# Third edge pass of a two-layer graph network: ScalarE instead of VectorE writes the one-hot matrices

## The chip, the core and the metric

The kernel runs on one core of one Trainium2 chip. The core has five engines that run their own instruction streams and meet only at semaphores: TensorE (PE, matmuls; PEld is its weight load), VectorE (DVE), ScalarE (ACT), GpSimd (POOL) and SyncE (SP). [...] The metric is the device time of one execution in microseconds, the median of several runs.

## The reference

6250 nodes with 256 features, 100000 directed edges sorted by target node `dst`. Two graph layers follow each other, each added to its input. Layer 0 is a graph attention (4 heads) and then a dot-product attention over the edges; layer 1, which the change concerns, is a typed attention with 8 heads and then a feed-forward block:

```python
xs_j = x_src[src]                                   # one row of 256 per edge
alpha = sum(xs_j * att_src[etype], -1) + sum(x_dst[dst] * att_dst[etype], -1)
alpha = where(alpha >= 0, alpha, 0.2 * alpha)
m = segment_max(alpha, dst)
a = exp(alpha - m[dst]);  denom = segment_sum(a, dst)
a = a / denom[dst] * edge_weight
out = segment_sum(xs_j * a, dst)                    # 8 heads of 32
```

So each of the three edge passes gathers one table row per edge, weights it, and sums the rows by target node.

## The kernel before, in words

`edge_pass` is written once and called three times, with a `Phase` named "gat", "attn" and "typed"; `ph.dot` is true in the second pass, `ph.typed` in the third. The order of work is written out by hand: each engine has a loop over *visits* `v`, in which every step has its place, and semaphores tie the loops together.

**Tiles and visits.** The edges are cut into 782 tiles of 128. POOL issues one indirect gather per tile (L274, `indirect_dma_start`), which reads 128 row numbers from SBUF (`src_by_edge`) and brings 128 rows of the table into a ring of 44 tiles. From the 12th group of four on, a group is issued when SP has raised `freed` for the group 11 before it, which SP does once the rows of that group have been scaled. SP also raises `arrived` (L264) as tiles land. The target nodes are cut into 49 blocks of 128; a visit is one tile seen against one block. Two visits are a pair `w`, 16 visits a *batch* `k`; there are 880 visits, 55 batches. A tile that spans two blocks is visited twice, so there are more visits than tiles.

**What a visit needs.** A one-hot matrix of 128 x 128 (f32) that has a one where an edge (row) belongs to a node of the block (column), and the scaled rows. PE multiplies the two into a PSUM bank (L460, `main(v)`; two visits are one sum of two f32 matmuls), and DVE adds the sum to the block's row of `acc` (L664, `add`).

**The third pass, engine by engine, in the order of one batch.**

- ACT copies the last 16 columns of every gathered row (the logit parts of the sources, `copy_tails`, L326, one instruction per pair), 35 visits ahead of its loop's `v`; each group of four visits waits for `arrived`. Once per batch it makes the exponentials (`weigh`, L335, L342, L343), after DVE's `shifted` and after the batch before is scaled. Its queue also issues the loads of tables (L285), segments and joins (L307, L308) and transposed one-hots (L293).
- PE spreads the targets' logit parts over the edges (`expand`, L427), turns logits and maxima (L438, L443, L444) and runs `main(v)`.
- DVE adds the logit parts (L516, which waits until all tails of the batch are copied, then L526, L540, L545), runs the segment maximum (L555 to L606), the shift (L613, L614), the edge weights (L620), scales the rows (`scale_rows`, L641, one instruction per pair), adds the sums (L664), and makes the one-hots (`onehots`, L629): one instruction for four visits compares an iota row with the edges' positions (`is_equal`), both operands in SBUF, and writes four of 12 slots in `m.onehots`. `main(v)` waits for it at every fourth visit.

**The second pass** makes its one-hots on ACT, two instructions per visit: `distance(v)` (L351) writes |position - iota| into one of four slots, `onehot(v)` (L359) turns it into relu(weight - weight * distance), which is the one-hot times the edge's weight, in one of eight slots; scale and bias of L359 are columns in SBUF there. `distance(v)` for odd `v` waits until the sums of visits up to `v` - 8 are done, which frees the slots.

Of the kernel before, what the change touches and what calls it, by code (L numbers as in the profile page):

```python
# [21 lines left out]
ACT = mybir.ActivationFunctionType  # L22
# [46 lines left out]
class Sems:  # L69


    def __init__(self, nc, ctx, prefix):
        self.nc, self.prefix, self.made = nc, prefix, {}
        ctx.callback(self.clear)
# [67 lines left out]
class Phase:  # L142


    def __init__(self, m, name, heads, table, width, summed, keys):
        self.name, self.H, self.R = name, heads, heads * G
        self.table, self.W, self.WS = table, width, summed
        self.keys = keys
        self.dot = name == "attn"
        self.typed = name == "typed"  # L150
        self.masked_at = {"gat": 0, "attn": 7, "typed": 0}[name]
        self.max_at = 13 if self.dot else 11
        self.X = m.big[:, 0:RING * width].rearrange("p (t w) -> p t w", w=width)
        self.twins = m.big[:, 0:RING * width].rearrange("p (t a w) -> p t a w", a=2, w=width)
        self.Y = m.big[:, RING * width:RING * width + YR * summed].rearrange("p (v w) -> p v w", w=summed)
        self.tails = 0 if self.dot else width - D
        self.tab = m.tab_of(keys)
# [4 lines left out]
VISIT_END = NBATCH * G  # L162
# [5 lines left out]
ONEHOTS = 12  # L168


def edge_pass(nc, m, dram, ph):
# [13 lines left out]
    def sum_ps(w):  # L185
        return ps[:, sum_banks[w % SB], 0:ph.WS]
# [21 lines left out]

    def onehot_at(v):

        return m.onehots[:, v % 8, :] if ph.dot else m.onehots[:, v % ONEHOTS, :]

    hot = 2 if ph.dot else HOT

# [28 lines left out]
    with ExitStack() as ctx:  # L243
        S = Sems(nc, ctx, ph.name)
        block = ctx.enter_context(nc.Block())

        def batch_at(v):

            k, g = (v + G) // G, v % G
            return k if 0 <= k < NBATCH else None, g  # L250
# [27 lines left out]
        def _(act):  # L278
# [75 lines left out]
            def onehot(v):  # L354
                k, g = divmod(v, G)
                act.wait_ge(S["distance"], v + 1)
                if v == VISIT_END - 1:
                    act.wait_ge(S["summed"], (v - 7) // 2)
                nc.scalar.activation(m.onehots[:, v % 8, :], m.dist[:, v % 4, :], ACT.Relu,  # L359
                                     scale=m.neg_weight[:, k % 2, g:g + 1], bias=m.weight[:, k % 2, g:g + 1]).then_inc(S["onehot"], 1)  # L360

# [14 lines left out]
            for v in range(-5 * G, VISIT_END):  # L376
                transfers(v)
                if ph.dot and 0 <= v + 1 < VISIT_END:
                    distance(v + 1)
                if ph.dot and v >= 0:  # L380
                    onehot(v)
                k, g = batch_at(v)
                if k is not None and g == weigh_at:
                    weigh(k)
                if ph.name == "gat" and 0 <= v // G + 3 < NBATCH:
                    if v % G == 2:
                        spacing(v // G + 3)
                    if v % G == 6:
                        transposed_onehot(v // G + 3)
                u = v + 2 * G - 1 + CHAIN_AHEAD  # L390
                if not ph.dot and 0 <= u < VISIT_END and u % 2 == 0:
                    if u % G == 0:
                        places = needs = ()
                        places, needs = places_of(ACT_ENGINE, u // 2, PAIRS), needs_of(ACT_ENGINE, u // G)
                    copy_tails(u // 2)
# [4 lines left out]
        @block.tensor  # L400
        def _(pe):
            def block_of(w, n):
                return nc.values_load_multi_w_load_instructions(
                    m.index[0:1, w:w + n], engines=[PE_ENGINE], min_val=0, max_val=NB - 1,
                    skip_runtime_bounds_check_because="visits() keeps them within the blocks")[1]

            def expand(v, blk):
                k, g = divmod(v, G)
                if g == 0:
                    if ph.name == "gat":  # L410
                        pe.wait_ge(S["onehot_t"], k + 1)
                    else:
                        pe.wait_ge(S[f"onehot_t{k % hot}"], (k // hot + 1) * 16)
                    if not ph.dot and k:
                        pe.wait_ge(S["taken"], k)
                spreading = onehot_t(k)[:, g * P:(g + 1) * P]
                if ph.dot:
                    if v % QUARTER == 0:
                        pe.wait_ge(S["arrived"], needs[g // QUARTER])
                    if v >= EB:  # L420
                        pe.wait_ge(S["dotted"], v + 1 - EB)
                    for s in range(3):
                        last = nc.tensor.matmul(ps[:, exp_banks[v % EB], 0:K], spreading, ph.tab[:, bass.ds(blk, 1), s, :].rearrange("p a k -> p (a k)"),  # L423
                                                start=(s == 0), stop=(s == 2))
                    last.then_inc(S["expanded"], 1)
                    return
                last = nc.tensor.matmul(expanded_at(g), spreading, ph.tab[:, bass.ds(blk, 1), :, :].rearrange("p a s k -> p (a s k)"), start=True, stop=True)  # L427
                if g == G - 1:
                    last.then_inc(S["expanded"], 1)

            def turn_logits(k):
                if ph.dot:
                    pe.wait_ge(S["dotted"], (k + 1) * G)
                else:
                    pe.wait_ge(S["logits"], k + 1)
                if k:
                    pe.wait_ge(S["shrink"], k)
                nc.tensor.transpose(logit_ps, logit(k), m.ident[:, :]).then_inc(S["turned"], 1)  # L438

            def turn_max(k):  # L440

                pe.wait_ge(S["growth"], k + 1)
                nc.tensor.matmul(grow_ps, m.ones[0:R, :], m.growth[0:R, 0:H], start=True, stop=True)  # L443
                nc.tensor.transpose(max_ps, m.seg_max[0:R, :], m.ident[0:R, 0:R]).then_inc(S["max_turned"], 1)  # L444

            def main(v):

                w = v // 2
                if not ph.dot and v % 4 == 0:
                    pe.wait_ge(S["onehots"], v // 4 + 1)  # L450
                if ph.dot:
                    pe.wait_ge(S["onehot"], v + 1)
                elif v % 2 == 0:
                    pe.wait_ge(S["scaled"], w + 1)
                if not ph.dot and v % G == 0:
                    pe.wait_ge(S["denominators"], v // G + 1)
                if v % 2 == 0 and w >= SB:
                    pe.wait_ge(S["added"], w + 1 - SB)
                rows = tile_at(places[v % G // 2], v, ph.WS) if ph.dot else Y[:, v % YR, :]
                last = nc.tensor.matmul(sum_ps(w), onehot_at(v), rows, start=(v % 2 == 0), stop=(v % 2 == 1))  # L460
                if v % 2:
                    last.then_inc(S["summed"], 1)

            blks = places = needs = ()
            for v in range(-2 * LEAD, VISIT_END):
                if ph.dot:
                    u = v + DOT_AHEAD + EB - 2
                    if 0 <= u < VISIT_END:
                        if u % G == 0:
                            blks, needs = block_of(u // 2, PAIRS), needs_of(PE_ENGINE, u // G)  # L470
                        expand(u, blks[u % G // 2])
                else:
                    k, g = (v + 2 * G + CHAIN_AHEAD) // G, (v + CHAIN_AHEAD) % G
                    for i in range(EXPAND_AT[g], EXPAND_AT[g + 1]) if 0 <= k < NBATCH else ():
                        if i == 0:
                            blks = block_of(k * PAIRS, PAIRS)
                        expand(k * G + i, blks[i // 2])
                if v >= 0:
                    if ph.dot and v % G == 0:
                        places = places_of(PE_ENGINE, v // 2, PAIRS)  # L480
                    main(v)
                k, g = chain_at(v)
                if k is not None:
                    if g == ph.masked_at + 1:
                        turn_logits(k)
                    if g == ph.max_at:
                        turn_max(k)

        @block.vector
        def _(dve):  # L490
# [191 lines left out]
            for v in range(-3 * G, VISIT_END + 2 * behind):  # L682
# [10 lines left out]
                    scale_rows(w + 1)  # L693
                if ph.dot and 0 <= v + DOT_AHEAD < VISIT_END:
                    dot(v + DOT_AHEAD)
                if not ph.dot and v % 4 == 2 and 0 <= v + 2 < VISIT_END:
                    onehots((v + 2) // 4)
                b, g = chain_at(v)
                for at, place, part in parts:
# [1333 lines left out]
```

## Time and profile before

| what | value |
|---|---|
| median of 3 runs | 4016.57 us (4015.43 to 4023.1) |
| the profiled execution | 4024.78 us, its span 4022.9 us |
| busy share of the span | PE 72%, PEld 52%, DVE 77%, ACT 36%, POOL 68% |
| mean granted TensorE clock | 0.859 of 2.4 GHz |

Engine lines give a group's source line, engine, operation, tiles and shapes; "idle before" is time in which the engine stood still directly ahead of such an instruction, with the releaser that ended it ("issue": nothing that the profile shows). The profiled execution took 8.2 us more than the median. The third pass lies between the barrier after the node stage ahead of it and the barrier ahead of the feed-forward stage, at about 2.56 to 3.63 ms of the span.

### The profile page before, as it was taken

The numbers are of one execution on the slowest core, as the hardware profiler recorded it, in microseconds if no ns is written. First come the engines' busy times: TensorE is split into PE (matmuls) and PEld (weight loads), VectorE is DVE, ScalarE is ACT, GpSimd is POOL, SyncE is SP. The second block draws the span as 40 slices with busy tenths as digits, with TensorE's granted clock in tenths as the row PEclk, the third lists the DMA queues.
The fourth block names the chain that finished last, engine by engine and source line by source line (L and its number), as shares of the span: only waits on it lengthen the run. The fifth ranks groups of instructions, "written<-read, shape, count | busy, mean of one in ns | idle before, by whom it ended". The sixth has DMA issues, their size and how long they took to land. (4 is left out here: it accounts for less than half of the span.)

```text
span 4022.9 us, 69913 instructions
## 1 busy us (share of the span) xinstructions
PE 2894.1 (72%) x14389; PEld 2079.2 (52%) x14389; DVE 3084.8 (77%) x9652; ACT 1447.1 (36%) x4590; POOL 2729.4 (68%) x2963
## 2 busy tenths in 40 slices
PE   5456666677776677777888878466666677777998
PEld 4334444444455455555555556334444444457998
DVE  6567777788897666677777769678888888997886
ACT  2322233233326555566666666211111111112332
POOL 3577777777750277777777735577777777755886
PEclk8677777787788889999999999778777778888999
DMA  4555555555544444454555536555555555533221
GB/s 130 161 159 162 160 162 160 171 163 172 169 113 112 139 136 137 137 142 137 142 143 143 142 94 217 166 145 145 146 147 145 150 148 151 150 104 91 73 72 50
DMA packets 290338, 561.51 MB, mean 140 GB/s; under 512 B 85318, under 2 KB 183278, under 8 KB 289998
## 3 DMA queue, kind: packets, MB, share of 16 engines
q0 software_dynamic: 115872, 326.30, 29.6%
q10 hardware_dynamic: 101462, 168.49, 13.8%
q1 hardware_dynamic: 72664, 63.00, 5.6%
q8 instruction: 115, 1.88, 0.2%
q14 instruction: 225, 1.84, 0.2%
HBM read 479.67 MB, written 77.89 MB: 139 GB/s over the span
## 5 line engine op out<-in xcount | busy, mean ns | idle before, releaser
L460 PE MATMUL psum<-big,onehots_or_distances 128*128 128x264 f32 (+2 forms) x5280 | 1836.8, 472 | 92.7 <-DVE big L641 42.8
L460 PEld LDWEIGHTS psum<-big,onehots_or_distances 128*128 128x128 f32 x5280 | 1001.1, 222 | 270.8 <-DVE big L641 68.6
L274 POOL DMA_INDIRECT big<-table_attn,src_by_edge x782 | 741.9, 949 | 439.2 <-issue 238.0
L274 POOL DMA_INDIRECT big<-table_gat,src_by_edge x782 | 782.0, 1000 | 256.5 <-issue 230.7
L274 POOL DMA_INDIRECT big<-table_typed,src_by_edge x782 | 786.1, 1005 | 249.5 <-issue 238.0
L326 ACT ACTIVATE dot_products<-big 128x8 f32 (+1 forms) x880 | 156.8, 213 | 1549.3 <-SPq L264 1456.6
L664 DVE TENSOR_TENSOR acc<-acc,psum 128x264 f32 (+2 forms) x1320 | 558.2, 423 | 101.2 <-issue 53.1
L641 DVE TENSOR_TENSOR big<-big,psum 128x512 f32<-128x512 f32 x880 | 594.0, 675 | 13.9 <-issue 4.8
L423 PE MATMUL psum<-big,onehot_t 128*128 x2640 | 451.3, 281 | 171.1 <-SPq L264 127.7
L506 DVE SCALAR_TENSOR_TENSOR dot_products<-psum,big 128x258 f32<-128x258 f32 x880 | 366.9, 420 | 194.6 <-PE psum L423 190.1
L423 PEld LDWEIGHTS psum<-big,onehot_t 128*128 128x128 bf16 x2640 | 258.1, 99 | 346.7 <-issue 224.3
L359 ACT ACTIVATE onehots_or_distances<-onehots_or_distances,weight,neg_weight 128x128 f32<-128x128 f32 x880 | 421.0, 478 | 0.0
L438 PE MATMUL psum<-ident,logit 128*64 128x128 f32 (+2 forms) x165 | 58.3, 353 | 433.8 <-DVE logit L547 222.4
L351 ACT ACTIVATE onehots_or_distances<-iota,tables 128x128 f32<-128x128 f32 x880 | 340.9, 387 | 69.0 <-PE psum L423 27.1
L629 DVE TENSOR_TENSOR onehots_or_distances<-iota,tables 128x512 f32<-128x512 f32 x440 | 299.8, 681 | 0.0
L438 PEld LDWEIGHTS psum<-ident,logit 128*64 128x64 f32 (+2 forms) x165 | 20.8, 126 | 482.1 <-DVE logit L547 245.4
L427 PEld LDWEIGHTS psum<-big 128*128 128x128 bf16 x1184 | 133.6, 120 | 212.3 <-issue 144.4
L443 PE MATMUL psum<-growth,ones 64*128 64x4 f32 (+2 forms) x330 | 68.0, 275 | 196.0 <-DVE growth L606 196.0
L1799 ACT ACTIVATE big<-psum,big 128x128 f32<-128x128 f32 x392 | 106.6, 383 | 230.9 <-PE psum L1838 230.9
L443 PEld LDWEIGHTS psum<-growth,ones 64*128 64x128 f32 (+2 forms) x330 | 53.5, 203 | 263.3 <-DVE growth L606 255.2
L1838 PEld LDWEIGHTS psum<-big 128*128 128x128 f32 x1568 | 186.5, 195 | 5.9 <-ACT big L1791 3.4
L1838 PE MATMUL psum<-big 128*128 128x128 f32 x1568 | 187.1, 279 | 2.8 <-ACT big L1791 2.8
(284 smaller groups left out, 4244.1 us busy)
## 6 DMA issues: line engine op xcount, KB each, us to landing
onehot_t<-onehots ACTq DMA_DIRECT2D x73, 512.0 KB
big<-visit_positions ACTq DMA_DIRECT2D x55, 512.0 KB
onehots<-big ACTq DMA_DIRECT2D x37, 512.0 KB
big<-onehots ACTq DMA_DIRECT2D x37, 512.0 KB
big<-in_x_dram SPq DMA_DIRECT2D x98, 128.0 KB, 2.5
big<-table_gat,src_by_edge POOLq DMA_INDIRECT x782
big<-table_attn,src_by_edge POOLq DMA_INDIRECT x782
big<-table_typed,src_by_edge POOLq DMA_INDIRECT x782
```

The source lines that it names most:

```text
L274: pool.indirect_dma_start(X[:, t % RING, :], None, ph.table, bass.IndirectOffsetOnAxis(ap=m.src[:, t:t + 1], axis=0)).then_inc(S[f"rows{t ...
L326: nc.scalar.activation(tails_at(k)[:, g:g + 2, :], twins_at(places[g // 2], D, D + T), ACT.Copy).then_inc(S["tails"], 1)
L351: nc.scalar.activation(m.dist[:, v % 4, :], m.iota[:, :], ACT.Abs, scale=-1.0, bias=column(k, 0)[:, g:g + 1]).then_inc(S["distance"], 1)
L359: nc.scalar.activation(m.onehots[:, v % 8, :], m.dist[:, v % 4, :], ACT.Relu, scale=m.neg_weight[:, k % 2, g:g + 1], bias=m.weight[:, k % ...
L423: last = nc.tensor.matmul(ps[:, exp_banks[v % EB], 0:K], spreading, ph.tab[:, bass.ds(blk, 1), s, :].rearrange("p a k -> p (a k)"), start= ...
L427: last = nc.tensor.matmul(expanded_at(g), spreading, ph.tab[:, bass.ds(blk, 1), :, :].rearrange("p a s k -> p (a s k)"), start=True, stop= ...
L460: last = nc.tensor.matmul(sum_ps(w), onehot_at(v), rows, start=(v % 2 == 0), stop=(v % 2 == 1))
L506: nc.vector.scalar_tensor_tensor(m.junk[:, v % 3, 0:K], ps[:, exp_banks[v % EB], 0:K], 1.0, tile_at(places[v % G // 2], v, K), ALU.mult, A ...
L629: nc.vector.tensor_tensor(m.onehots[:, at:at + 4, :], m.iota[:, :].unsqueeze(1).to_broadcast([P, 4, P]), column(k, 0)[:, g:g + 4].unsqueez ...
L641: nc.vector.tensor_tensor(Y[:, at:at + 2, 0:D].rearrange("p a (h c) -> p a h c", h=H), rows, row_weights[:, g:g + 2, :].unsqueeze(3).to_br ...
L664: nc.vector.tensor_tensor(row, row, sum_ps(w), ALU.add).then_inc(S["added"], 1)
L1838: last = nc.tensor.matmul(ps[:, 2 + 2 * (p % 2) + f // 4, (f % 4) * P:(f % 4 + 1) * P], w1_t[:, c, f * P:(f + 1) * P], uT[:, p % 2, c * P: ...
```

## The change

In the third pass ACT makes the one-hots, by `distance` and `onehot` as in the second pass but without weights: relu(1 - distance), with scale -1.0 as a constant and the bias a column of ones. ACT's loop makes `distance(v + 3)` and `onehot(v + 2)` at visit `v`, in front of the other steps of that visit. DVE's `onehots` is no longer called there, and PE's `main(v)` waits for `onehot` at every visit; the slots are 8 for one-hots and 4 for distances, of the same 12.

```diff
+        self.by_scalar = name != "gat"
...
-        return m.onehots[:, v % 8, :] if ph.dot else m.onehots[:, v % ONEHOTS, :]
+        return m.onehots[:, v % 8, :] if ph.by_scalar else m.onehots[:, v % ONEHOTS, :]
...
                     act.wait_ge(S["summed"], (v - 7) // 2)
+                if ph.typed:
+                    nc.scalar.activation(m.onehots[:, v % 8, :], m.dist[:, v % 4, :], ACT.Relu, scale=-1.0, bias=m.ones[:, 0:1]).then_inc(S["onehot"], 1)
+                    return
...
                 if ph.dot and v >= 0:
                     onehot(v)
+                if ph.typed and 0 <= v + 3 < VISIT_END:
+                    distance(v + 3)
+                if ph.typed and 0 <= v + 2 < VISIT_END:
+                    onehot(v + 2)
...
-                if not ph.dot and v % 4 == 0:
+                if not ph.by_scalar and v % 4 == 0:
                     pe.wait_ge(S["onehots"], v // 4 + 1)
-                if ph.dot:
+                if ph.by_scalar:
                     pe.wait_ge(S["onehot"], v + 1)
-                elif v % 2 == 0:
+                if not ph.dot and v % 2 == 0:
                     pe.wait_ge(S["scaled"], w + 1)
...
-                if not ph.dot and v % 4 == 2 and 0 <= v + 2 < VISIT_END:
+                if not ph.by_scalar and v % 4 == 2 and 0 <= v + 2 < VISIT_END:
                     onehots((v + 2) // 4)
```

The diff adds lines, so that a line of the kernel after has a number higher by 1 (L326 is L327) to 8 (L641 is L649). On ACT, around the exponentials of a batch late in the third pass, this stood before (`weigh`, then the loads of the ring places into registers, the tail copies of two pairs, and the issue of the segments' load):

```order
L342 ACTIVATE psum<-shifted 128x128
L343 ACTIVATE big<-shifted 128x16x8
L235 TENSOR_LOAD index
L241 TENSOR_LOAD index
L241 ISA x8
L326 ISA
L326 ACTIVATE dot_products<-big 128x32
L326 ISA
L326 ACTIVATE dot_products<-big 128x32
L307 DMA seg<-visit_segments 128x1x385
```

In the changed kernel the same place reads as follows; L352 is `distance`, L361 the new `onehot`:

```order
L344 ACTIVATE big<-shifted 128x16x8
L236 TENSOR_LOAD index
L242 TENSOR_LOAD index
L242 ISA x8
L327 ISA
L327 ACTIVATE dot_products<-big 128x32
L352 ACTIVATE onehots_or_distances<-iota,tables 128x128
L361 ACTIVATE onehots_or_distances<-onehots_or_distances,ones 128x128
L352 ACTIVATE onehots_or_distances<-iota,tables 128x128
L361 ACTIVATE onehots_or_distances<-onehots_or_distances,ones 128x128
L327 ISA
L327 ACTIVATE dot_products<-big 128x32
```

Two visits of one-hots have moved between any two tail copies, and so ahead of what follows on ACT's queue. On DVE, behind the logits of a batch, this stood before:

```order
L545 SCALAR_TENSOR_TENSOR logit<-dot_products 128x16x8
L629 TENSOR_TENSOR onehots_or_distances<-iota,tables 128x512
L235 TENSOR_LOAD index
L620 TENSOR_TENSOR psum<-psum,tables 128x128
L641 ISA
L641 TENSOR_TENSOR big<-big,psum 128x2x256
```

In the changed kernel:

```order
L553 SCALAR_TENSOR_TENSOR logit<-dot_products 128x16x8
L236 TENSOR_LOAD index
L628 TENSOR_TENSOR psum<-psum,tables 128x128
L649 ISA
L649 TENSOR_TENSOR big<-big,psum 128x2x256
```

The comparison is gone from its four places per batch, and nothing else moves on DVE.

## Rows read from the trace of the kernel before

**Rows 1.** Third pass: stretch, length, busy PE, PEld, DVE, ACT, POOL (instructions), clock.

```profile
2650.10:2968.90 318.80, 202.42 (x832) 133.19 (x832) 257.31 (x704) 35.15 (x178) 244.43 (x245) 0.80 0.53 146
...
3302.10:3582.20 280.10, 205.43 (x833) 136.68 (x832) 256.66 (x706) 36.14 (x176) 215.19 (x214) 0.82 0.54 148
```

**Rows 2.** Waits from 2580 to 3590 us: total, times, longest.

```profile
ACT dot_products L326 <- SPq L264: 792.9, 182, 6.5
POOL big L274 <- issue: 235.3, 772, 0.3
...
DVE dot_products L516 <- ACT dot_products L326: 108.0, 30, 11.6
...
PE psum L443 <- DVE growth L606: 88.1, 53, 2.3
```

**Rows 3.** Groups by line, the whole span: gathers of passes three and two.

```profile
L274 POOL DMA_INDIRECT big<-table_typed,src_by_edge x782 | 786.1, 1005 | 249.5 <-issue 238.0 <-POOLq L83 11.5
...
L274 POOL DMA_INDIRECT big<-table_attn,src_by_edge x782 | 741.9, 949 | 439.2 <-issue 238.0 <-POOLq L83 201.2
```

**Rows 4.** The gathers of the third pass by line: duration minimum, median, maximum.

```profile
L274 POOL DMA_INDIRECT big<-table_typed,src_by_edge x782: 942/947/1471, 2566.7 to 3589.9; - x196
```

**Rows 5.** Timeline of POOL: start, duration; a gather at 2633 and two long ones.

```profile
2633.27 0.95 POOL L274 DMA_INDIRECT big<-table_typed,src_by_edge  x1 [0.30 <-issue]
2634.52 0.95 POOL L274 DMA_INDIRECT big<-table_typed,src_by_edge  x1 [0.30 <-issue]
...
2642.02 1.46 POOL L274 DMA_INDIRECT big<-table_typed,src_by_edge  x1 [0.30 <-issue]
...
3584.54 1.26 POOL L274 DMA_INDIRECT big<-table_typed,src_by_edge  x1 [0.30 <-issue]
```

**Rows 6.** Timeline of DVE at the same moments.

```profile
2633.09 0.69 DVE L641 TENSOR_TENSOR big<-big,psum 128x512 f32<-128x512 f32 x1
...
2641.98 0.69 DVE L629 TENSOR_TENSOR onehots_or_distances<-iota,tables 128x512 f32<-128x512 f32 x1
2642.58 0.35 DVE L604 SCALAR_TENSOR_TENSOR seg_max<-seg,joined_t,with_first 128x128 f32<-128x128 f32 x1
...
3584.30 0.67 DVE L629 TENSOR_TENSOR onehots_or_distances<-iota,tables 128x512 f32<-128x512 f32 x1
```

**Rows 7.** Timeline of ACT in the second pass, one-hots back to back.

```profile
1802.78 0.39 ACT L351 ACTIVATE onehots_or_distances<-iota,tables 128x128 f32<-128x128 f32 x1
1803.07 0.48 ACT L359 ACTIVATE onehots_or_distances<-onehots_or_distances,weight,neg_weight 128x128 f32<-128x128 f32 x1
1803.46 0.39 ACT L351 ACTIVATE onehots_or_distances<-iota,tables 128x128 f32<-128x128 f32 x1
```

**Rows 8.** Timeline of ACT in the third pass, around the exponentials of a late batch.

```profile
3531.23 0.24 ACT L335 ACTIVATE psum<-psum,first_hot 128x8 f32<-128x8 f32 x1 [3.11 <-DVE big L641]
...
3533.49 0.35 ACT L326 ACTIVATE dot_products<-big 128x32 f32 x2 [1.37 <-issue]
...
3534.77 0.52 ACTq L308 DMA_DIRECT2D joins<-visit_joins  x1
```

**Rows 9.** Timeline of PE in the third pass, just after a wait of 6 us.

```profile
3009.84 1.24 PE L460 MATMUL psum<-big,onehots_or_distances 128*128 128x272 f32 x2
...
3010.98 1.25 PE L460 MATMUL psum<-big,onehots_or_distances 128*128 128x272 f32 x2
...
3016.32 0.70 PE L460 MATMUL psum<-big,onehots_or_distances 128*128 128x272 f32 x2
```

**Rows 10.** Timeline of three engines, first L516 and end of the third pass.

```profile
2589.56 0.42 DVE L516 TENSOR_TENSOR dot_products<-dot_products,psum 128x256 f32<-128x256 f32 x1 [9.58 <-ACT dot_products L326]
...
3593.39 0.35 ACT L326 ACTIVATE dot_products<-big 128x32 f32 x2 [1.22 <-SPq L264]
...
3599.17 0.41 DVE L516 TENSOR_TENSOR dot_products<-dot_products,psum 128x256 f32<-128x256 f32 x1
...
3629.22 0.44 DVE L664 TENSOR_TENSOR acc<-acc,psum 128x272 f32 x1 [0.21 <-DVE acc L664]
```

## The prediction

> **What bounds the kernel now.** Only the third edge pass is touched, so I read that pass. The chain of work that ended last does not reach it (it stays in the feed-forward stage), so I went through the busy time by stage, the waits, the groups by line and the timelines. The busy time of two stretches of 16 batches [rows 1] shows DVE as the busiest: 256.66 of 280.10 us late in the pass, 16.0 us per batch. Early in the pass a batch takes 318.80 / 16 = 19.9 us with the same DVE work, so there something else sets the pace. The waits [rows 2] say what: ACT waits 792.9 us for gathered rows to arrive, and DVE waits at L516 for ACT's tail copies in 30 of 55 batches, 108.0 us in all. Behind both stands POOL. Its gathers follow each other with a gap of 0.3 us from the first at 2566.7 to the last at 3589.9 us [rows 2, 4]: 772 of its gaps are "issue", none is a wait for a free ring place. The gathers alone thus set 1023 us, and the pass ends about 40 us after the last is issued [rows 4, 10]. DVE is close behind: late in the pass it is often just as slow as POOL.
>
> The second fact is in the gathers' own duration. In the third pass one takes 1005 ns in the mean, in the second 949 [rows 3], but the third pass's median is 947 [rows 4]: a few are long. I laid the timelines of POOL and DVE over each other. 107 gathers take over 1.1 us, the first at 2642.02 (1.46 us), the last at 3584.54 (1.26 us), and every one begins while DVE's one-hot comparison L629 runs, begun up to 0.4 us earlier: 2641.98 and 3584.30 [rows 5, 6]. L629 was under way at the start of 115 gathers, and 107 of them were long. L641, of the same size and length but with one operand in PSUM, was under way at 134 starts, and none was long (2633.09 against 2633.27). So it is this instruction that holds POOL up, by 0.3 to 0.5 us each time; together the 107 are 44.2 us over the median.
>
> **The change part by part.**
>
> *Removed: 220 comparisons on DVE.* They take 0.60 us each from start to start (2641.98 to 2642.58 [rows 6]), so 2.4 us of a batch's 16.0; DVE is left with 13.6. With them go the long gathers: 782 x (1005 - 949) ns = 44 us off the gather stream, the mean of the second pass taken as the new one, since there the same instruction runs without a comparison on DVE [rows 3]. Bounds: 0 if another DVE operation takes the comparison's place, 45 if all fall to the median. I take 44. A gather then costs 0.947 + 0.305 = 1.25 us, as 2633.27 to 2634.52 [rows 5], and a batch of 245 / 16 = 15.3 gathers 19.2 us early, of 13.4 gathers 16.75 us late [rows 1].
>
> *Added: 880 pairs of instructions on ACT.* In the second pass `distance` starts 0.29 us ahead of the next instruction and `onehot` 0.39 us [rows 7], 0.68 us a visit. The new `onehot` has the operands of `distance` (constant scale, one column as bias), so I take 0.29 for it as well: 0.58 us a visit, 9.3 us a batch. The rest of ACT's batch, now without the waits that cover it: from the exponentials to the first tail copy 2.26 us (3531.23 to 3533.49, of which 1.37 is register loading), then the segments' and joins' issue until 3535.29, another 1.8 [rows 8], six more tail copies at 0.15 to 0.18, and two short issues. That is 9.3 + 2.3 + 1.8 + 1.0 + 0.5 = about 15 us against 16.75 for the late gathers. Bounds: 0.39 + 0.39 us for a visit, nothing overlapped, makes 18.0 us; with the short issues hidden it is 14.5. I take 15: ACT fits, but with a tenth to spare.
>
> Here the Trainium skill can be weighed against the row. Its page "ScalarE: Activation LUTs" (Rules for kernel authors) says to put relu and adds on VectorE, not on ScalarE. By engine time this case agrees: 0.15 us a visit on DVE against 0.58 on ACT. By that rule alone the change adds 510 us of work to save 132. The busy rows decide otherwise, since ACT has only 36.14 us to do in 280.10 now [rows 1]. The same page (What ACT_TABLE_LOAD costs) gives about 93 ns less for each column operand that an activation doesn't have; by it the visit would cost 0.59 us, and the sum would be the same.
>
> *Moved: what ACT's queue holds up.* One-hots now stand in one queue with tail copies that wait for arrivals, 35 visits ahead. Between the second-last and the last tail copy of a batch lie two visits of one-hots, 1.2 us, and DVE's L516 waits for that last copy. If nothing covered this it would be 55 x 1.2 = 66 us. What covers it is DVE's new slack, 16.75 - 13.6 = 3.1 us a batch, and the ring: POOL needs a tile scaled only some 40 tiles (44 visits) later, while by the loops DVE is 32 to 35 visits behind the arrivals when L516 starts. PE gets a wait at each visit instead of each fourth; it sits where PE would wait for scaled rows, and ACT can make one-hots up to seven visits ahead of PE. I cost both at nothing within the batch.
>
> *The end of the pass.* Now the last tails are copied by 3593.7, but DVE reaches its L516 only at 3599.17, 5.4 us late, and then needs 30.5 us to 3629.66 [rows 10], with 8 comparisons (4.8 us) in it. After: DVE is no longer late but waits 1.2 us for the two visits on ACT (-4.2); of the 4.8 I count 4, because in the last batch ACT's 0.9 + 9.3 us of exponentials and one-hots come near DVE's 10.9; a microsecond each for ACT being behind and for PE at its lower clock comes back. Sum -6, bounds 0 and -9.
>
> *Sum.* -44 - 6 = -50 us, against the profiled execution's 4024.78: 3975. That execution lies 8.2 us over the median of the runs, so the median becomes 4016.6 - 50 = 3967 us. The stages around the pass are not touched.
>
> **The rivals.**
>
> *ACT becomes the late bound.* If a visit costs 0.78 us and a batch 18.0, the 16 late batches take 1.25 us each more than the gathers, 20 us; the gain falls to about 28: 3989 us. For it: ACT is at 90% by my sum, and its waits come in lumps of four visits. Against it: the second pass runs 0.68 us a visit in an unbroken row, with a dearer operand.
>
> *The gathers don't speed up.* Something else, such as L641 at new moments, holds them. Then only the end's few microseconds are gained: 4011 us. Against it: 134 starts under L641 without one long gather.
>
> *PE becomes the bound, slower.* PE now gets its one-hots visit by visit, and may never work long enough without a gap to hold its upper clock. After a wait of 6 us it runs at the lower level, 1.2 GHz: 1.14 us from one visit's sum to the next (3009.84 to 3010.98), where later a sum takes 0.70 instead of 1.25 [rows 9]. All 16 visits so are 18.3 us, and with the wait for L606 that stands in its row (88.1 / 53 = 1.7 [rows 2]) 20.0. The pass has 18.7 us a batch now (2589.56 to 3599.17 over 54 [rows 10]); above that the change loses, and at 20.0 it costs 54 x 1.3 = 70: 4087 us. Against it: PE falling behind has no gaps and so gets its clock back, as at 3016.32 [rows 9], and the clock is 0.80 to 0.82 with gaps of 6 us a batch [rows 1]. The Trainium skill, "TensorE: Matmul & The Clock Gate" (What's actually happening), calls the lower rate the default that only activity lifts, which is this rival's mechanism; by that rule, the rows at 3009 and 3016 agree.
>
> *DVE was the bound.* Then 220 x 0.6 = 132 us would go. Excluded: at 1.25 us each the gathers alone take 979 of the pass's 1063.
>
> **How the numbers follow.** Chances: forecast 0.77 (3955 to 3980), ACT late 0.11 (3980 to 3998), gathers unchanged 0.04, slower by PE or by a full ring 0.08. A measurement of this kernel can tell about 0.2%, 8 us, from no change; the unchanged gathers lie within that, the first two cases are faster: 0.88, 0.04, 0.08. The range takes the first case and nearly all of the second: 3955 to 3994.
>
> **What would show it.** Right: the third pass's gathers at 945 to 955 ns in the mean with gaps of 0.3 us and no wait on `freed`; first to last gather 979 us; DVE waiting at L516 in nearly every batch; ACT at some 600 us more busy time or less; L516 of the last batch within 3 us of the last tail. Wrong: gathers still over 1.2 us under some other DVE line; POOL waiting for ring places; PE waiting for `onehot` in long stretches late in the pass, or a granted clock near 0.5 in it.

## The result: 3969.4 us, and the profile after

The changed kernel takes 3969.39 us (median of 4 runs, 3965.64 to 3974.42) against 4016.0 before: a ratio of 0.9877, 95% interval 0.9861 to 0.9892. The ratio is one of means and counts the profiled execution of before too; the two medians alone give 0.9884. The profiled execution after took 3965.64 us with a span of 3963.7.

In the page's groups by line (busy us, mean ns of one, then idle time before them) the third pass's gathers now last as long as the second pass's, and a new ACT line stands beside L352:

```profile
L275 POOL DMA_INDIRECT big<-table_gat,src_by_edge x782 | 781.5, 999 | 254.5 <-issue 232.7
L275 POOL DMA_INDIRECT big<-table_typed,src_by_edge x782 | 741.7, 948 | 249.3 <-issue 237.9
L352 ACT ACTIVATE onehots_or_distances<-iota,tables 128x128 f32<-128x128 f32 x1760 | 681.8, 387 | 117.7 <-issue 42.0
...
L361 ACT ACTIVATE onehots_or_distances<-onehots_or_distances,ones 128x128 f32<-128x128 f32 x880 | 339.8, 386 | 0.0
```

Against [rows 3] the typed gather went from 1005 to 948 ns, and its gaps are still "issue". The first pass, which the change leaves alone, still has 999, 1000 before. By line, with minimum, median and maximum, and the first and last start:

```profile
L275 POOL DMA_INDIRECT big<-table_typed,src_by_edge x782: 942/946/1101, 2559.3 to 3538.0; - x196
```

The maximum of 1471 [rows 4] is gone. From first to last gather is 978.7 us, where it was 1023.2: 44.5 less.

The waits of the third pass (total, times, longest):

```profile
ACT dot_products L327 <- SPq L265: 316.1, 160, 12.5
POOL big L275 <- issue: 236.7, 777, 0.3
PEld psum L468 <- ACT onehots_or_distances L361: 220.4, 291, 4.0
DVE dot_products L524 <- ACT dot_products L327: 164.0, 53, 11.8
...
PE psum L468 <- ACT onehots_or_distances L361: 126.9, 84, 3.5
...
PE psum L451 <- DVE growth L614: 20.0, 28, 2.3
```

Read against [rows 2]: DVE now waits at its L524 (the old L516) in 53 of 55 batches instead of 30, so it has stopped being nearly the bound. ACT's waits for arrivals fell from 792.9 to 316.1 us; the new work lies in them. PE's wait for growth shrank from 88.1 to 20.0, and a new one stands beside it, for the one-hots, 126.9 us in 84 waits; it falls along the pass, from 57.5 us in the first third (up to 2900) to 27.4 in the last (from 3230). POOL has no wait for a ring place.

Two stretches, cut from one L524 to another, 17 batches early and 15 late (length; busy PE, PEld, DVE, ACT, POOL; clock):

```profile
2642.85:2966.44 323.59, 232.64 (x883) 137.67 (x884) 234.01 (x680) 197.00 (x732) 244.68 (x260) 0.78 0.54 152
3299.49:3545.27 245.78, 190.71 (x784) 119.14 (x782) 206.12 (x600) 173.11 (x649) 181.34 (x191) 0.82 0.53 152
```

Per batch DVE has 13.7 to 13.8 us, 16.0 before [rows 1]; ACT 11.5 to 11.6. The early batch takes 19.0 us, the late one 16.4.

The end of the pass, timelines of POOL, ACT and DVE (start, duration):

```profile
3537.99 0.95 POOL L275 DMA_INDIRECT big<-table_typed,src_by_edge  x1 [0.30 <-issue]
...
3543.50 0.22 ACT L327 ACTIVATE dot_products<-big 128x32 f32 x1
...
3545.27 0.41 DVE L524 TENSOR_TENSOR dot_products<-dot_products,psum 128x256 f32<-128x256 f32 x1
...
3571.40 0.44 DVE L672 TENSOR_TENSOR acc<-acc,psum 128x272 f32 x1 [0.35 <-PE psum L468]
```

From the last gather to the pass's end at 3571.84 is 33.9 us; before it was 39.8 [rows 4, 10]. The whole pass, from its first gather, takes 1012.5 us instead of 1063.0. The profiled executions differ by 59.1 us: 50.4 in the pass, 7.4 ahead of it (the first gather at 2559.3 instead of 2566.7, in stages that the change doesn't touch) and 1.3 behind it. The medians differ by 46.6.

### The profile page after: what moved, and what is told of

It is laid out like the page before. It is cut to its first block and busy times, and to the rows that moved or that the text cites. A ratio compares the mean times of both kernels' runs of the same rounds, so it can differ in the third digit from the quotient of the medians.

```text
span 3963.7 us, 71402 instructions
## 1 busy us (share of the span) xinstructions
PE 2908.2 (73%) x14389; PEld 2050.5 (52%) x14389; DVE 2959.3 (75%) x9432; ACT 1957.7 (49%) x6350; POOL 2683.6 (68%) x2963
## 3 DMA queue, kind: packets, MB, share of 16 engines
q10 hardware_dynamic: 101462, 168.49, 13.8%
## 5 line engine op out<-in xcount | busy, mean ns | idle before, releaser
L468 PE MATMUL psum<-big,onehots_or_distances 128*128 128x264 f32 (+2 forms) x5280 | 1854.7, 473 | 195.2 <-ACT onehots_or_distances L361 126.9
L468 PEld LDWEIGHTS psum<-big,onehots_or_distances 128*128 128x128 f32 x5280 | 970.5, 219 | 411.8 <-ACT onehots_or_distances L361 220.4
L275 POOL DMA_INDIRECT big<-table_typed,src_by_edge x782 | 741.7, 948 | 249.3 <-issue 237.9
L352 ACT ACTIVATE onehots_or_distances<-iota,tables 128x128 f32<-128x128 f32 x1760 | 681.8, 387 | 117.7 <-issue 42.0
L327 ACT ACTIVATE dot_products<-big 128x8 f32 (+1 forms) x880 | 175.5, 212 | 1010.0 <-SPq L265 949.8
L649 DVE TENSOR_TENSOR big<-big,psum 128x512 f32<-128x512 f32 x880 | 594.4, 676 | 14.7 <-issue 5.5
L361 ACT ACTIVATE onehots_or_distances<-onehots_or_distances,ones 128x128 f32<-128x128 f32 x880 | 339.8, 386 | 0.0
L1856 PE MATMUL psum<-big 128*128 128x256 f32 x784 | 177.2, 379 | 0.0
L435 PE MATMUL psum<-big 128*128 x1184 | 133.5, 193 | 55.9 <-issue 35.0
```

Source lines behind the costliest of these rows:

```text
L275: pool.indirect_dma_start(X[:, t % RING, :], None, ph.table, bass.IndirectOffsetOnAxis(ap=m.src[:, t:t + 1], axis=0)).then_inc(S[f"rows{t ...
L352: nc.scalar.activation(m.dist[:, v % 4, :], m.iota[:, :], ACT.Abs, scale=-1.0, bias=column(k, 0)[:, g:g + 1]).then_inc(S["distance"], 1)
L649: nc.vector.tensor_tensor(Y[:, at:at + 2, 0:D].rearrange("p a (h c) -> p a h c", h=H), rows, row_weights[:, g:g + 2, :].unsqueeze(3).to_br ...
L1856: last = nc.tensor.matmul(ps[:, 6 + p % 2, 0:D], g[:, p % 2, f, :], w2_t[:, f, :], start=(f == 0), stop=(f == FC - 1))
```

## The experiments

The theory: L629 on DVE, with both operands in SBUF, holds up gathers that start under it (the lock, in what follows); the change gains by taking it off DVE. Rivals: the gain is DVE's freed time, whatever the operands; or ACT's added work nearly ate the gain. Ratios are against the kernel before, run on the same chip. By its ratio the changed kernel would take 3969.9, 3971.6 and 3971.4 us beside the runs e0 to e3, e4 to e7, and e8 with e9. The edits are cut to what matters: waits, copies and allocations that go with them are mostly left out.

**Control and operand, without ACT.** To put iota into PSUM (where PE's sums lie) a bank must be free, so the third pass gets three banks for its sums instead of four (e0); e1 adds the copy of iota, and DVE compares as before.

```diff
 # e0, e1, e2, e3
-    SB = 3 if ph.dot else 4
+    SB = 4 if ph.name == "gat" else 3
 # e1: the comparison's other operand
-m.iota[:, :].unsqueeze(1)
+(ps[:, 7, 0:P] if ph.typed else m.iota[:, :]).unsqueeze(1)
 # e1, e3: at the start of the pass
+            if ph.typed:
+                nc.vector.tensor_copy(ps[:, 7, 0:P], m.iota[:, :]).then_inc(S["cleared"], 1)
```

> The kernel before with three instead of four PSUM banks for the sums of the third pass, so that one bank is free for the next runs; DVE adds a sum one pair later instead of two. It is a control for what follows. Both theories: the third pass's gathers stay at about 1005 ns in the mean, the time within 0 to +15 us of before (4016 to 4031), because DVE waits a little more for PE's sums.

> The control with one difference: DVE still makes the one-hots of the third pass, in the same instructions of the same length, but reads the iota row from PSUM instead of SBUF. If the comparison's two SBUF operands hold up the gathers (my theory), the gathers fall to about 949 ns and the pass from its first to its last gather to 979 us, though DVE has as much to do as before; DVE, at some 16.9 us a batch against 16.75, then ends 5 to 10 us behind: 30 to 44 us less than the control. If what counted was DVE's load (the rival), the gathers stay at 1005 ns and the time is that of the control within 8 us.

Measured: e0 4013.04 us, 0.9986 (0.9977 to 0.9996); e1 3982.63 us, 0.9912 (0.9895 to 0.9928). Groups by line, e0's and then e1's:

```profile
L274 POOL DMA_INDIRECT big<-table_typed,src_by_edge x782 | 775.3, 991 | 250.0 <-issue 238.0 <-POOLq L83 12.1
```

```profile
L274 POOL DMA_INDIRECT big<-table_typed,src_by_edge x782 | 740.7, 947 | 248.5 <-issue 238.0 <-POOLq L83 10.5
...
L629 DVE TENSOR_TENSOR onehots_or_distances<-psum,tables 128x512 f32<-128x512 f32 x220 | 149.9, 681 | 0.0
```

The control missed a little: one bank fewer was to cost nothing or some microseconds, and it was 6 us faster, with gathers of 991 ns instead of 1005. How many gathers meet a comparison depends on how the two engines happen to be aligned, and so this term has a spread of its own: 91 gathers took over 1.1 us in e0, 34.1 us over the median together, against 107 and 44.2 before. From e0 to e1 the comparison stays on DVE at the same 681 ns, and only one operand's memory differs: 30.4 us less. That is the lock without any relief of DVE.

That e1's gathers didn't just meet fewer comparisons, the timelines tell. A gather that began while a comparison still had over 0.15 us to run was long (over 1.1 us) in 107 of 115 cases before, in 91 of 102 in e0, and in none of 92 in e1. One of these 92:

```profile
3394.53 0.67 DVE L629 TENSOR_TENSOR onehots_or_distances<-psum,tables 128x512 f32<-128x512 f32 x1
3394.58 0.95 POOL L274 DMA_INDIRECT big<-table_typed,src_by_edge  x1 [0.30 <-issue]
```

They also tell how long the lock lasts. All of the long gathers, before and in e0, end 0.81 to 0.83 us after the comparison does, whether they began 0.02 or 0.36 us into it: 2642.02 + 1.46 is 0.81 behind 2641.98 + 0.69 [rows 5, 6]. So the lock holds until the comparison's end, and what a gather loses is what was left of the comparison less some 0.13 us.

**The reverse: the changed kernel, with a spare comparison back on DVE.** ACT makes the one-hots that are used; DVE compares as before into a tile that nobody reads, against iota in SBUF (e2) or in PSUM (e3).

```diff
+                nc.vector.tensor_tensor(m.rel_row[:, 0, 0:4 * P].rearrange("p (a n) -> p a n", a=4), m.iota[:, :].unsqueeze(1).to_broadcast([P, 4, P]),
+                                        column(k, 0)[:, g:g + 4].unsqueeze(2).to_broadcast([P, 4, P]), ALU.is_equal).then_inc(S["spared"], 1)
...
+                if ph.typed and v % 4 == 2 and 0 <= v + 2 < VISIT_END:
+                    spare((v + 2) // 4)
 # e3: ps[:, 7, 0:P] for m.iota[:, :]
```

> The kernel after, with three banks for the sums, in which DVE makes the old comparison as well, at its old places and from SBUF, into a spare tile that nobody reads. Both theories: gathers back at about 1000 ns and most of the gain gone, 4005 to 4030 us. It is one half of a pair.

> The other half of the pair: the same idle comparison on DVE with the iota row in PSUM. DVE's load is that of the kernel before. My theory: gathers at about 949 ns, 3970 to 3990 us, so 30 to 44 us less than the half that reads SBUF. The rival (DVE's load): gathers at about 1000 ns and the time of the other half within 8 us.

Measured: e2 4011.97 us, 0.9985 (0.9975 to 0.9994); e3 3978.94 us, 0.9913 (0.9893 to 0.9934). e2's groups and e3's:

```profile
L275 POOL DMA_INDIRECT big<-table_typed,src_by_edge x782 | 775.1, 991 | 248.4 <-issue 237.9 <-POOLq L83 10.5
L646 DVE TENSOR_TENSOR big<-iota,tables 128x512 f32<-128x512 f32 x220 | 150.2, 683 | 0.1
```

```profile
L275 POOL DMA_INDIRECT big<-table_typed,src_by_edge x782 | 740.0, 946 | 248.0 <-issue 237.9 <-POOLq L83 10.1
L646 DVE TENSOR_TENSOR big<-psum,tables 128x512 f32<-128x512 f32 x220 | 149.8, 681 | 0.0
```

The spare comparison alone brings the whole loss back, with ACT making every one-hot; moving its one operand to PSUM removes 33.0 us of it. By the timelines 89 of 97 gathers were long in e2, and none of 88 in e3. Who makes the one-hots matters little in itself (e2 is 1.1 us below e0, e3 3.7 below e1); what DVE reads while gathers start matters.

The Trainium skill, "SBUF — State Buffer" (SBUF: two separate sides), says that the port pair which VectorE and GpSimd share is an exclusive lock, taken by a VectorE instruction with two SBUF inputs only against a GpSimd instruction that reads SBUF. These four runs agree: 991 ns with two SBUF inputs, 946 to 947 with one in PSUM.

e1 and e3 stay 9 to 13 us behind the changed kernel. The last L516 (L524) comes 995.2 us after the pass's first gather in e1 and in e3 alike, at 986.0 in the changed kernel, at 1032.5 before and 1023.3 in e0. In e1 it runs at 3563.38, 12 us behind the last tail copy at 3551.2: with short gathers, a DVE that still compares is the late bound. The changed kernel also has the fourth bank, and no run tells what that adds to the 9 to 13 us.

**The first pass too.** It keeps its comparison on DVE; e4 only moves its operand, as in e1. e8 gives its one-hots to ACT, as the change did for the third pass.

```diff
 # e4
-m.iota[:, :].unsqueeze(1)
+(ps[:, 3, 384:512] if ph.name == "gat" else m.iota[:, :]).unsqueeze(1)
 # e8
-        self.by_scalar = name != "gat"
+        self.by_scalar = True
-                if ph.typed and 0 <= v + 3 < VISIT_END:
+                if not ph.dot and 0 <= v + 3 < VISIT_END:
```

> The kernel after, with the first pass's comparison (which stays on DVE there) reading the iota row from a PSUM bank that the first pass doesn't use. My theory: the same hold-up goes there, its gathers fall from 999 to about 948 ns, and the time falls by another 30 to 41 us, to 3928 to 3940. The rival (DVE's load is what counted in the third pass): DVE's load in the first pass is unchanged, so the time of the kernel after, 3961 to 3977.

> The kernel after, with the first pass's one-hots made by ACT as well, in the same form. There ACT also has two activations of 2 us in each batch for the transposed one-hots. By the run with a third activation ACT's other work in a batch is 17.2 - 16 x 0.88 = 3.2 us, so 3.2 + 9.4 + 4.0 + some 0.5 for two more issues = 17.1 us against 16.75 for the late gathers. If DVE's load is what held the run with the iota row in PSUM to a third of its gain, this removes it: gathers at 948 ns, no waits for ring places, 3928 to 3942 on the scale of the kernel after (3969). If ACT's long activations and their waits hold up the one-hots instead, 3958 or more.

Measured: e4 3958.13 us, 0.9847 (0.9831 to 0.9864), only 13.5 better than the changed kernel would be there; e8 3929.16 us, 0.9774 (0.9756 to 0.9792), 42 better, and the best version here. The first pass's gathers, e4's and then e8's:

```profile
L275 POOL DMA_INDIRECT big<-table_gat,src_by_edge x782 | 742.0, 949 | 279.0 <-issue 227.3 <-SPq L268 41.7 <-POOLq L83 10.0
```

```profile
L275 POOL DMA_INDIRECT big<-table_gat,src_by_edge x782 | 743.2, 950 | 253.3 <-issue 235.3 <-POOLq L83 9.9 <-SPq L268 8.1
```

e4 missed. The lock went, from 999 to 949 ns, which is 39.5 us of gathers, but POOL's waits on SPq L268, for a ring place, grew from 11.3 to 41.7 us. From first to last gather the pass only went from 1024.6 to 1010 us. In e8 the gathers are as short, the wait is 8.1, and first to last gather takes 985.6. The two differ in who makes the one-hots, and taking them off DVE is worth two thirds of the gain there in its own right. PE waited only 2.3 us for DVE's one-hots in e4, so it is most likely DVE's time that counts; no run takes that apart.

**ACT's price.** e5 makes the relu's scale a column in SBUF, e6 adds a third activation to each visit (its result is not read), e7 puts a visit's one-hots behind its tail copies in ACT's queue.

```diff
 # e5
-ACT.Relu, scale=-1.0, bias=m.ones[:, 0:1])
+ACT.Relu, scale=m.minus[:, 0:1], bias=m.ones[:, 0:1])
 # e6
+                    nc.scalar.activation(m.spare[:, :], m.iota[:, :], ACT.Abs, scale=-1.0, bias=column(k, 0)[:, g:g + 1]).then_inc(S["spared"], 1)
 # e7: these four lines move behind copy_tails(u // 2)
                if ph.typed and 0 <= v + 3 < VISIT_END:
                    distance(v + 3)
                if ph.typed and 0 <= v + 2 < VISIT_END:
                    onehot(v + 2)
```

> The kernel after, with the scale of -1 read from a column instead of a constant, so that the second activation of a visit has the operands that it has in the second pass: 0.68 us a visit on ACT instead of 0.58, 16.5 us a batch instead of 15. The late gathers need 16.75. If ACT's share is as I worked it out, the gathers stay at 948 ns, and the time rises by no more than 8 us (ACT falls a little behind at the end). If ACT already bounds the late batches, the rise is 0.1 us x 880 = 88 us over the pass, or some 30 us for the late third alone.

> The kernel after, with a third activation per visit on ACT, which writes a spare tile: 0.88 us a visit, 19.7 us a batch, over the 17.8 that the gathers need in the mean. ACT must now set the pace: 54 batches at 19.7 to 20.0 instead of 17.8 make 100 to 120 us, so 4070 to 4090, slower than before; POOL must wait for ring places, and DVE for tails. If the time stays below 4010, ACT has much more room than I worked out.

> The kernel after, with the one-hots behind the tail copies in each of ACT's visits instead of ahead of them, so that one visit of one-hots less, 0.6 us, stands between an arrival and the last tail copy of a batch. My theory: the ring and DVE's slack cover it; DVE's waits at its first logit step shrink by up to 0.6 us a batch, the gathers stay as they are, and the time is the same within 3 us. The rival (the order on ACT's queue costs something in every batch): 55 x 0.6 = up to 33 us less.

Measured: e5 3975.53 us, 0.9886 (0.987 to 0.9903), no difference that its interval tells. e7 3972.81 us, 0.9882 (0.9865 to 0.9898), none either. e6 3994.89 us, 0.9938 (0.9922 to 0.9955): slower by 23, but nowhere near the 100 that I expected; POOL did wait for ring places in that pass, but only 4.3 us.

e7's waits of DVE show that the visit which it moves behind the last tail copy did delay that copy, and that the cover holds:

```profile
DVE dot_products L524 <- ACT dot_products L327: 135.0, 46, 11.8
```

That is 29 us less waiting than the 164.0 above, 0.5 us a batch, and no time gained by it.

e6 shows what ACT has to spare. One late batch of ACT without a wait for arrivals, by windows (length, busy ACT, clock):

```profile
3421.97:3439.19 17.22, 15.95 (x61) 0.80 0.54 153
```

And its timeline at the end of the pass, ACT's tail copies and DVE's L527 (the old L516):

```profile
3543.56 0.22 ACT L327 ACTIVATE dot_products<-big 128x32 f32 x1
...
3545.43 0.22 ACT L327 ACTIVATE dot_products<-big 128x32 f32 x1
...
3547.30 0.22 ACT L327 ACTIVATE dot_products<-big 128x32 f32 x1
...
3547.62 0.42 DVE L527 TENSOR_TENSOR dot_products<-dot_products,psum 128x256 f32<-128x256 f32 x1 [2.19 <-ACT dot_products L327]
...
3564.83 0.42 DVE L527 TENSOR_TENSOR dot_products<-dot_products,psum 128x256 f32<-128x256 f32 x1 [2.21 <-ACT dot_products L327]
```

The copies follow each other at 1.87 us without a wait for arrivals, two visits and a copy apart, and the last batches take 17.21 us. Here ACT is the late bound: the last L527 is 19.6 us later than the changed kernel's L524, though the gathers end only 5.4 us later. Two visits and a copy's 0.12 us make the 1.87, so a visit of three activations is 0.875 us, and sixteen are 14.0 us of the batch; the other 3.2 are all the rest of ACT's batch.

**The comparison in halves.** The kernel before, with two instructions of two visits each in the third pass.

```diff
+                n = 2 if ph.typed else 4
+                for i in range(0, 4, n):
+                    last = nc.vector.tensor_tensor(m.onehots[:, at + i:at + i + n, :], m.iota[:, :].unsqueeze(1).to_broadcast([P, n, P]),
```

> The kernel before, with the third pass's comparison split in two instructions of two visits each, some 0.35 us instead of 0.68. If a gather that begins under a comparison waits for the end of that instruction (my theory), a hold-up is at most half as long: gathers at 965 to 980 ns in the mean, the longest near 1.2 us, and in spite of some 20 us more work on DVE the time falls to 3990 to 4010. The rival (DVE's load): gathers at about 1000 ns, and 4020 to 4040.

Measured: 4002.14 us, 0.9958 (0.9944 to 0.9972). The gathers as a group, and then by line with minimum, median and maximum:

```profile
L274 POOL DMA_INDIRECT big<-table_typed,src_by_edge x782 | 761.1, 973 | 247.4 <-issue 238.1 <-POOLq L83 9.3
```

```profile
L274 POOL DMA_INDIRECT big<-table_typed,src_by_edge x782: 942/949/1467, 2558.5 to 3556.7; - x196
```

The mean fell from 1005 to 973 ns, in the range that was expected, and the stream from 1023.2 to 998.2 us, but the longest gather stayed at 1467 ns, which I had not expected. The timeline shows why; both halves stand in its first line, 0.75 us from the first's start to the second's end:

```profile
2719.04 0.75 DVE L631 TENSOR_TENSOR onehots_or_distances<-iota,tables 128x256 f32<-128x256 f32 x2
...
2719.14 1.47 POOL L274 DMA_INDIRECT big<-table_typed,src_by_edge  x1 [0.30 <-issue]
```

The gather ends 0.82 us after the second half. So do 28 others that began under a first half: the two halves overlap a little and hold the gather one after the other. Other gathers are let go after the first half (they end 0.82 us behind that one). So the split lets some gathers through sooner and leaves the longest hold as it was; the expectation that a hold is at most half as long then was wrong.

## Why the prediction was right, point by point

**The lock.** Right. The mean of the second pass was the right price for the new gather (949 taken, 948 measured), and the stream shrank by 44.5 us where 44 were counted. That excludes the rival that the gathers don't speed up, and e0 to e3 show the cause.

Two of its readings were loose. L629 was under way at 165 starts, not 115; the 115 are those with over 0.15 us of it left. And 18 long gathers began under L641 as well, all in its last 0.05 us, when the next L629 had already begun; so L641 is still not the cause. The account of the engines at the start is also too simple: they meet not only at semaphores, since here DVE holds POOL up without one.

But the step said too simply what the 44 us need. They count in full only because the change also relieves DVE. In e1, with the lock gone and the comparisons still on DVE, the last L516 comes 995.2 us after the first gather instead of 1032.5: 37.3 us, of which the control e0 (1023.3) already has 9.2, with its fewer long gathers. From e1 to the changed kernel come another 9.2 (to 986.0), and from L516 to the end it takes 26.6 us where it took 30.5 before, 3.9 less. 37.3 + 9.2 + 3.9 = 50.4. I put the last two down to the comparisons' time on DVE; that the fourth bank has no part in them isn't shown. The rival "DVE was the bound" was rightly excluded for the kernel before, and it is the second bound, just behind the first.

**ACT fits.** Right, with the size off. A visit costs 0.58 us, as taken. From ACT's timeline in the changed kernel, one visit and the start of the next, and a tail copy behind the exponentials:

```profile
3424.39 0.38 ACT L352 ACTIVATE onehots_or_distances<-iota,tables 128x128 f32<-128x128 f32 x1
3424.68 0.39 ACT L361 ACTIVATE onehots_or_distances<-onehots_or_distances,ones 128x128 f32<-128x128 f32 x1
...
3424.97 0.39 ACT L352 ACTIVATE onehots_or_distances<-iota,tables 128x128 f32<-128x128 f32 x1
...
3452.57 0.23 ACT L327 ACTIVATE dot_products<-big 128x32 f32 x1 [0.76 <-issue]
```

The mis-sized term is the rest of ACT's batch, "about 15 us" in all: I added 2.3 + 1.8 + 1.0 + 0.5 = 5.6 us as if nothing overlapped, and e6 measures 3.2. The last line above shows where a part went: the register loading ahead of the copies leaves a gap of 0.76 us where it left 1.37 [rows 8], probably because it now runs while earlier activations are still executing. ACT's batch is 16 x 0.585 + 3.2 = 12.6 us; the changed kernel's own waits say the same (17.83 us a batch less 316.1 / 55 = 5.7 of waits: 12.1). Of the late gathers' 16.75 us a quarter is to spare, not a tenth. I repeated the error in the expectation of e6, where it made 19.7 out of 17.2. The rival "ACT becomes the late bound" names a real limit, which e6 crosses at 0.87 us a visit.

**The queue.** Right: costed at nothing, and e7 puts 0.5 us of waiting a batch on it, with no time behind it. L524 followed the last tail copy by 1.8 us instead of 5.8.

**The end of the pass.** -6 predicted, -5.9 measured, and the agreement is better than the parts. L516 comes 1.6 us after the last tail's end instead of 5.4 (-3.9, where -4.2 was counted), that tail comes 1.9 us later after the last gather (1 counted, for ACT being behind), and from L516 to the end it takes 3.9 us less (3 counted, net of PE's lower clock). Misses of a microsecond cancelled; that much is luck.

**PE.** It does wait for one-hots, 126.9 us, but the granted clock stayed at 0.78 to 0.82 and the pass runs at (3545.27 - 2582.32) / 54 = 17.8 us a batch, below the 18.7 from which that rival would have decided. The wait stands where PE waited before, at least in part: the one for growth is 68 us smaller.

**The sum.** -50 for the pass, -50.4 measured. The median came out 2.4 us above 3967. The profiled execution of before lay 8.8 us above the 4016.0, that of after 3.7 below its own median, so 12.5 of the 59.1 us between them are run-to-run, and 46.6 are left. A hit to 2.4 us is closer than such a spread lets one forecast.

## What to carry to other kernels

When one engine's instructions come in two lengths, lay its timeline over the other engines' and count which of their instructions were running at the start of each long one; a single line that explains them all is a cheap thing to move or to rewrite. Before a bound is removed, work out the next one: the same cure was worth 30 us in one pass and 13 in the other, most likely because DVE was the next bound there, while handing the work to an idle engine lifted both. An in-order engine's batch isn't the sum of its parts read from a trace in which it mostly waited, since what showed as gaps there can go under queued work later.

## What was unexpected of the hardware

An ordinary float32 comparison with both inputs in SBUF holds up an indirect gather that begins under it, by up to half a microsecond (942 to 1471 ns [rows 4]); a gather that is held ends 0.82 us after the comparison, wherever in it it began. The same comparison with one input in PSUM, no shorter (681 ns), doesn't do this. The comparison itself is hardly lengthened: before, 215 of the 220 took 0.67 to 0.69 us, and five that began within 0.03 us of a gather's start took 0.70 to 0.75. These five gathers took 943 to 947 ns, so they were not held.

An operand's kind has a price on ACT: in e5 the same relu with its scale in a column took 479 ns, by the group of that line, against 386 with a constant. The Trainium skill, "ScalarE: Activation LUTs" (What ACT_TABLE_LOAD costs), gives 93 ns for each such column; this agrees to the nanosecond. Back to back the difference is 0.1 us a visit, which ACT's waits covered.
